# Retention attention with tile relative rotation and decay, a state carried by a matmul, and head values written by column-tiled matmuls

**Trace summary.** One profiled execution on the slowest core, in us unless ns is written; L12 is line 12 of the kernel. 1 busy time (PEld: TensorE's weight loads), 2 busy tenths in 40 slices (PEclk: granted clock), 3 DMA queues, 4 the chain that ended last, 5 costly groups with the idle time before them and its releaser, 6 DMA issues.

```text
span 108.2 us, 4058 instructions
## 1 busy us (share of the span) xinstructions
PE 86.8 (80%) x1550; PEld 69.1 (64%) x1550; DVE 84.0 (78%) x290; ACT 80.0 (74%) x254; POOL 51.9 (48%) x86
## 2 busy tenths in 40 slices
PE   6948757995995799969979999882998999375780
PEld 6944435655944795937947959771978997142560
DVE  5559899699689448998999969574353999997760
ACT  4021699997799499999999999998033679998950
POOL 8624825034422602263298528100048799987800
PEclk9999999999999759999999999999999999955559
DMA  1889311101001000110100201000000000111133
GB/s 49 183 277 331 80 44 33 28 0 39 15 0 30 24 0 6 30 25 0 30 24 12 52 6 30 25 6 0 6 0 0 0 6 0 48 51 48 48 97 97
DMA packets 8819, 4.82 MB, mean 45 GB/s; under 512 B 1377, under 2 KB 8545, under 8 KB 8801
## 3 DMA queue, kind: packets, MB, share of 16 engines
q1 hardware_dynamic: 8800, 4.58, 15.6%
HBM read 2.47 MB, written 1.05 MB: 33 GB/s over the span
## 4 chain that ended last, share of the span: by engine, by line
DVE 25%; PE 20%; issue 20%; ACT 19%; POOL 5%; DMA 4%; SPq 2%; DVEq 0%; ACTq 0%; POOLq 0%
ACT VX L449 10%; PE pA L938 5%; PE pQ L880 5%; DMA K<-consts 4%; ACT KX L436 4%; PE pY L949 3%; DVE T L592 3%; DVE st L753 2%; DVE ZC L768 2%; ACT QG L460 2%; POOL H L392 2%; DVE SC L630 1%; ACT SG L423 1%; DVE VD L604 1%; DVE mv L757 1%
## 5 line engine op out<-in xcount | busy, mean ns | idle before, releaser
L449 ACT COPY VX<-VD 32x64 f32<-32x64 f32 x128 | 30.9, 241 | 3.7 <-DVE VD L604 0.8
L319 POOL TENSOR_TENSOR QK<-T 128x256 f32<-128x256 f32 x16 | 11.8, 737 | 23.3 <-DVE T L592 23.3
L938 PE MATMUL pA<-QG,KX 128*128 128x128 f32 x128 | 18.0, 288 | 1.7 <-ACT KX L436 1.2
L938 PEld LDWEIGHTS pA<-QG,KX 128*128 128x128 f32 x128 | 16.4, 201 | 2.4 <-issue 2.4
L880 PE MATMUL pQ<-Wqkv,HT 128*128 128x384 f32 x32 | 14.1, 528 | 1.7 <-DMA Wg<-wgate 1.7
L638 DVE TENSOR_TENSOR AM<-pA,K 128x512 f32<-128x512 f32 x16 | 10.9, 680 | 4.9 <-PE pA L938 4.9
L436 ACT ACTIVATE KX<-pK,K 128x256 f32<-128x256 f32 x32 | 12.6, 476 | 0.2
L460 ACT COPY QG<-pR 32x256 f32<-32x256 f32 x28 | 10.1, 362 | 2.0 <-PE pR L912 1.4
L949 PEld LDWEIGHTS pY<-AM,VX 128*32 128x32 f32 x512 | 6.1, 114 | 8.3 <-issue 3.5
L949 PE MATMUL pY<-AM,VX 128*32 128x32 f32 x512 | 7.6, 200 | 3.9 <-ACT VX L449 2.2
L959 PE MATMUL pY<-QG,SC 128*32 128x32 f32 x512 | 10.0, 227 | 0.0
(11 more groups left out here) (128 smaller groups left out, 201.2 us busy)
## 6 DMA issues: line engine op xcount, KB each, us to landing
X<-x SPq DMA_DIRECT2D x8, 128.0 KB, 4.2
VB<-VD SPq DMA_DIRECT2D x32, 32.0 KB, 1.9
out<-OUT SPq DMA_DIRECT2D x7, 128.0 KB, 1.8
K<-consts SPq DMA_DIRECT2D x1, 430.5 KB, 4.6
Wmod<-wmod SPq DMA_DIRECT2D x1, 256.0 KB, 4.4
Wqkv<-wqkv SPq DMA_DIRECT2D x1, 192.0 KB, 3.4
Wmod<-wmod SPq DMA_DIRECT2D x1, 128.0 KB, 2.3
out<-OUT SPq DMA_DIRECT2D x2, 64.0 KB, 1.7
```

The lines of the kernel that those rows point to most:

```text
L319: pool.tensor_tensor(QK[:, g % 2, i, :], T1[:, n % 2, :], T2[:, n % 2, :], ALU.add)\
L449: act.copy(VX[L * j:L * j + L, b, m::NJ, :, D * j:D * j + D], src[L * m:L * m + L, :, :, D * j:D * j + D]).then_inc(vx_ready, 1)
L938: ins = pe.matmul(pA[n % 2][:, P * m:P * m + P], KX[:, b, NJ * i + m, :, :].rearrange("p j s -> p (j s)"), QG[:, b, :, t], start=True, sto ...
```

**Starting point.**

| what | value |
|---|---|
| time, median of 3 runs | 110.37 us |
| the profiled execution, its span | 108.2 us |
| PE, DVE, ACT, POOL busy | 86.8, 84.0, 80.0, 51.9 us |
| first scores of the 8 passes start at | 15.65, 26.66, 36.04, 44.21, 51.95, 59.23, 65.65, 71.46 us |
| PE idle for ACT's values (L449), whole span | 2.2 us in 2 waits |
| ACT copies of values, VX<-VD (L449) | 128 copies, 30.9 us busy, 241 ns each |
| ACT copies of queries, QG<-pR (L460) | 28 copies, 10.1 us busy, 362 ns each |
| DVE scan (L630), copy (L624) and product (L626) for the states, each | 760, 753, 612 ns |
| granted clock of PE, 36 to 42 us | 0.72 |

**Reference program.**

```python
q, k, v = jnp.split(x @ w_qkv.T, 3, axis=-1)            # 16 heads of 8
q, k = _rope_xpos(q, k, T)      # q * (cos * scale) + rot(q) * (sin * scale); k has 1 / scale
mask[h, t, s] = gamma[h] ** (t - s) if t >= s else 0    # gamma = 1 - 2 ** (-5 - h)
scores = einsum('bhtd,bhsd->bhts', q, k) * 8 ** -0.5 * mask
y = einsum('bhts,bhsd->bhtd', scores, v)
yn = groupnorm_over_8_channels_and_all_tokens(y) * gn_weight + gn_bias
out = (silu(x @ w_gated.T) * yn) @ w_proj.T
...
x = x + ga * out
h = _layernorm(x) * (1 + cb) + sb
x = x + gb * (int8_quantized_matmul(h) + bias)
```

**Change tried.** The rotation and decay tables are now relative to the start of a tile of 128 tokens and hold both rotation and decay, so the same table serves every tile; the value product with the decay (`decay_v`) becomes a copy, and the output product (`decay_y`) a copy on ACT. The states at the chunk starts of a tile are prefix sums: the values are laid out by DMA (`prefix_v`) so that chunk m lies in the blocks m to 3, and one matmul with a constant matrix (`carry`) rotates and decays the state of the tile before and adds it to all five blocks. The scan, its copy and its table `DEC` are gone. The block values `VX` come from 32 matmuls of 32 columns per pass (`project_heads_v`), which are copied by 4 copies on ACT. The queries are transposed into the bank of the keys, copied once by ACT and spread by 4 DMAs on the queue of SyncE. The layer norm of groups 2 to 7 moves from DVE to POOL (`center`), and the gate projection to the end of the pass. A cut of the diff (removed lines that stand in the code above are left out):

```diff
-WIDTHS = dict(ident=P, ropec=TILES * 2 * D, ropes=TILES * 2 * D, mask=P, qdec=L, vdec=H, jmask=NJ, kmask=L,
-              decay=SLOTS, heads=P)
+WIDTHS = dict(ident=P, ropec=2 * C, ropes=2 * C, carry=P, mask=L, kmask=L, jmask=NJ, heads=P)
...
+    freq = (np.float32(1.0) / np.float32(10000.0) ** (half / np.float32(D))).astype(np.float64)
+    step = ((half + 0.4 * D) / (1.4 * D)).astype(np.float64) ** (1.0 / 512.0)
+    growth = gamma[:, None] * step[None, :]
...
+    def frame(fn, sign):
+        return fn(p[:, None] * freq[None, :])[:, None, :] * growth[None] ** (sign * p[:, None, None])
...
+    carry = np.zeros((H, 2, D // 2, H, 2, D // 2))
+    for h in range(H):
+        for i in range(D // 2):
+            cos, sin, by = np.cos(P * freq[i]), np.sin(P * freq[i]), growth[h, i] ** P
+            carry[h, 0, i, h, 0, i] = carry[h, 1, i, h, 1, i] = by * cos
+            carry[h, 1, i, h, 0, i] = by * sin
+            carry[h, 0, i, h, 1, i] = -by * sin
     head_of = p // D
...
+        "ropec": np.concatenate([scale * table(cq, cq), table(ck, ck)], axis=1),
+        "ropes": np.concatenate([scale * table(-sq, sq), table(-sk, sk)], axis=1),
+        "carry": carry.reshape(P, P),
+        "mask": np.arange(L)[None, :] >= (p % L)[:, None],
+        "kmask": (head_of % NJ)[:, None] == (np.arange(L) // D)[None, :],
...
-        VX = sb("VX", [P, 2, NC, NG, L])
-        VB = sb("VB", [P, 2, GT, NJ, C])
+        VX = sb("VX", [P, 2, NC * NG, NJ, D])
+        VB = sb("VB", [P, 2, NJ, GT, C])
         AM = sb("AM", [P, 3, NJ * P])
-        KV = sb("KV", [C, 2, L, SLOTS])
-        SC = sb("SC", [C, 2, L, SLOTS])
-        DEC = sb("DEC", [C, L, SLOTS])
+        SC = sb("SC", [C, 4, BLOCKS, L])
...
-            def spread_v(g):
+            def prefix_v(g):
                 b = g % 2
                 sp.wait_ge(vd_ready, GT * (g + 1))
                 if g >= 2:
-                    sp.wait_ge(kv_psum, g - 1)
+                    sp.wait_ge(kv_psum, GT * (g - 1))
                 for m in range(NJ):
                     rows = slice(L * m, L * m + L)
-                    sp.dma_start(VB[rows, b, :, m, :], VD[rows, b, :, :]).then_inc(vb_loaded[b], 16)
+                    sp.dma_start(VB[rows, b, m:NJ].rearrange("p k i c -> p k (i c)"),
+                                 VD[rows, b].rearrange("p i c -> p (i c)")[:, None, :].to_broadcast([L, NJ - m, GW]))\
+                        .then_inc(vb_loaded[b], 16)
+            def spread_q(g):
+                b = g % 2
+                sp.wait_ge(qt_ready, g + 1)
+                if g == 0:
+                    sp.wait_ge(qg_zeroed, 1)
+                if g >= 2:
+                    sp.wait_ge(y_psum, g - 1)
+                for q in range(NG):
+                    rows = slice(L * q, L * q + L)
+                    sp.dma_start(QG[rows, b, q, :], QT[rows, b, :]).then_inc(qg_loaded[b], 16)
+            spread_q(0)
             sp.wait_ge(vb_zeroed, 1)
-            for g in range(GROUPS):
-                spread_v(g)
+            prefix_v(0)
+            for g in range(1, GROUPS):
+                spread_q(g)
+                prefix_v(g)
...
+            def center(g):
+                pool.wait_ge(ln1_rstd, g + 1)
+                pool.wait_ge(ht_psum, g - 1)
+                for i in range(GT):
+                    n = GT * g + i
+                    pool.tensor_scalar(XN[:, g % 2, i, :], X[:, n, :], mv1[:, n, 0:1], rs1[:, n:n + 1],
+                                       ALU.subtract, ALU.mult).then_inc(xn_ready, 1)
...
-            def spread_v(g, chunks=range(NJ)):
+            def spread_v(g):
                 b = g % 2
-                act.wait_ge(vx_zeroed, 1)
...
+                act.wait_ge(vj_psum, g + 1)
+                if g == 0:
+                    act.wait_ge(vx_zeroed, 1)
+                if g >= 2:
+                    act.wait_ge(y_partial, GT * (g - 1))
+                for j in range(NJ):
+                    rows = slice(L * j, L * j + L)
+                    act.copy(VX[rows, b, :, j, :], pH[rows, GW:2 * GW].rearrange("p (k e) -> p k e", e=D))\
+                        .then_inc(vx_ready, 1)
+            def keep_q(g):
+                act.wait_ge(kt_psum, g + 1)
+                if g >= 2:
+                    act.wait_ge(qg_loaded[g % 2], 16 * NG * (g // 2))
+                act.copy(QT[:, g % 2, :], pK[:, 0:GW]).then_inc(qt_ready, 1)
+            def keep_y(g):
+                act.wait_ge(y_psum, g + 1)
+                if g < EARLY:
+                    act.wait_ge(g_psum, g + 1)
+                act.copy(Y[:, GW * g:GW * g + GW], pY[:, 0:GW]).then_inc(y_ready, 1)
             norm_in(0)
             norm_in(1)
-            spread_v(0, range(NJ // 2))
+            spread_v(0)
+            keep_q(0)
             spread_k(0)
-            gate_in(0)
-            spread_v(0, range(NJ // 2, NJ))
-            gate_in(1)
-            spread_q(1)
+            keep_q(1)
             norm_in(2)
             spread_k(1)
             spread_v(1)
-            gate_in(2)
+            keep_y(0)
+            gate_in(0)
             norm_in(3)
             for g in range(1, GROUPS):
                 if g + 1 < GROUPS:
-                    spread_q(g + 1)
+                    keep_q(g + 1)
                     spread_k(g + 1)
                     spread_v(g + 1)
-                if g + 2 < EARLY:
-                    gate_in(g + 2)
+                keep_y(g)
+                if g < EARLY:
+                    gate_in(g)
                 if g + 3 < GROUPS:
                     norm_in(g + 3)
...
-                dve.tensor_tensor(T1[:, n % 2, :].rearrange("p (a h d) -> p a h d", a=2, h=H),
...
+                dve.tensor_tensor(T1[:, n % 2, :], ps[:, 0:2 * C], const["ropec"], ALU.mult).then_inc(rope_parts, 1)
+                by_half = lambda u: u.rearrange("p (h r i) -> p h r i", r=2, i=D // 2)
+                dve.tensor_tensor(by_half(T2[:, n % 2, :]), by_half(ps[:, 0:2 * C])[:, :, ::-1, :],
+                                  by_half(const["ropes"]), ALU.mult).then_inc(rope_parts, 1)
+            def keep_v(g, i):
                 b, n = g % 2, GT * g + i
-                ps = pQ[n % 2]
                 if i == 0 and g >= 2:
                     dve.wait_ge(vb_loaded[b], 16 * NJ * (g // 2))
-                    dve.wait_ge(vx_ready, NJ * NJ * (g - 1))
...
+                dve.tensor_copy(VD[:, b, i, :], pQ[n % 2][:, 2 * C:3 * C]).then_inc(vd_ready, 1)
+            def states(n):
+                dve.wait_ge(kv_psum, n + 1)
+                if n >= 4:
+                    dve.wait_ge(y_psum, n // GT - 1)
+                dve.tensor_tensor(SC[:, n % 4], pR[:, 0:BLOCKS * L].rearrange("p (k e) -> p k e", e=L),
+                                  const["kmask"][:, None, :].to_broadcast([C, BLOCKS, L]), ALU.mult)\
                     .then_inc(states_ready, 1)
             def mask_scores(n):
                 dve.wait_ge(a_psum, n + 1)
                 if n >= 3:
                     dve.wait_ge(y_partial, n - 2)
-                dve.tensor_tensor(AM[:, n % 3, :].rearrange("p (m t) -> p m t", m=NJ),
-                                  pA[n % 2][:].rearrange("p (m t) -> p m t", m=NJ),
-                                  const["mask"][:, None, :].to_broadcast([P, NJ, P]), ALU.mult).then_inc(a_ready, 1)
+                dve.tensor_tensor(AM[:, n % 3, :].rearrange("p (m t) -> p m t", t=L),
+                                  pA[n % 2][:].rearrange("p (m t) -> p m t", t=L),
+                                  const["mask"][:, None, :].to_broadcast([P, NJ * NG, L]), ALU.mult)\
+                    .then_inc(a_ready, 1)
...
-            dve.wait_ge(consts_loaded, 16)
-            dve.tensor_copy(DEC[:], const["decay"][:, None, :].to_broadcast([C, L, SLOTS])).then_inc(mod_step, 1)
...
-                pe.matmul(pQ[n % 2][:, 0:3 * C], HT[:, g, P * i:P * i + P], Wqkv[:], start=True, stop=True)\
+                tokens = HT[:, g, P * i:P * i + P]
+                pe.matmul(pQ[n % 2][:, 0:2 * C], tokens, Wqkv[:, 0:2 * C], start=True, stop=True)
+                pe.matmul(pQ[n % 2][:, 2 * C:3 * C], tokens, Wqkv[:, 2 * C:3 * C], start=True, stop=True)\
                     .then_inc(qkv_psum, 1)
-            def q_spread(g):
...
+            def project_heads_v(g):
+                pe.wait_ge(ht_ready, min(g + 2, GROUPS))
+                if g >= 1:
+                    pe.wait_ge(vx_ready, NJ * g)
+                values = Wqkv[:, 2 * C:3 * C].rearrange("c (q j e) -> c j q e", q=NG, j=NJ)
+                for k in range(NC):
+                    for j in range(NJ):
+                        ins = pe.matmul(pH[L * j:L * j + L, GW + L * k:GW + L * k + L], HT[:, g, L * k:L * k + L],
+                                        values[:, j], start=True, stop=True, skip_group_check=True)
+                ins.then_inc(vj_psum, 1)
             def project_gate(g):
-                pe.wait_ge(ht_ready, max(g + 1, 2))
-                if g >= 1:
-                    pe.wait_ge(g_ready, g)
```

(132 more changed lines are left out.)

80 lines of the change are left out of this document (16 added, 64 removed).

**Forecast.** The prediction took TensorE to carry most of the attention loop. First scores near 17.3 us and a 62.9 us loop end near 80.2 us, 3 us later: 110.4 + 3 = 113.4 us; predicted 113.2 us, range 108.5 to 117.

**Effect.** Run time went up by 6.1%.

| kernel | time, median (all runs) | ratio to the kernel before, 95% interval |
|---|---|---|
| before | 110.4 us (109.28 to 111.73) | |
| after | 117.02 us (116.22 to 118.27) | 1.0606 [1.0499, 1.0712] |

The change makes the kernel slower by 6.6 us. It lies 3.8 us above the forecast of 113.2 us, just above the top of its range (117.0 us). The profiled execution of the kernel after took 117.45 us, with a span of 115.3 us against 108.2 us.

A forecast was written before the change was run, and what follows sets the result against it.

The forecast's parts named there:

- ACT and VectorE would leave the path: Attention loop: with ACT's sixteen copies per pass cut to four and VectorE relieved, both fit well inside a pass.
- A steady pass of 8.3 us: Attention loop: a full TensorE pass takes about 7.9 us without waits, 8.3 us with short waits.
- 6.1 us of old work: Steady pass: TensorE work kept from before, the 6.69 us pass with a 0.60 us wait counted inside it.
- 1.1 us for the head values: Steady pass: 32 further column-tiled matmuls, priced like the state products of the same shape at 1.17 us, less slight overlap.
- 0.7 us for two carries: Steady pass: two new 160-column carry matmuls add 0.3 to 0.38 us each, scaled from a 384-column projection of 0.91 us.
- 0.4 us of short waits: Steady pass: short TensorE waits between states, mask and products raise it from 7.9 to 8.3 us.
- The first scores near 17.3 us: First pass: queries go through a PSUM copy, four DMA issues and a 1.9 us landing, starting later than 15.65 us.
- a loop of 62.9 us: First scores to residuals: 6 x 8.3 + 11.4 + 1.7 = 62.9 us, against 61.6 us before.
- the tail is the same: After the loop: nothing changes, so a loop ending 3 us later gives 110.4 + 3 = 113.4 us.
- 6.4 + 5.0 = 11.4 us: Passes 6 and 7, with no projection ahead of them, take about 6.4 and 5.0 us.
- The other side: Early four passes drop to 7.9 us, later ones hide added matmuls: 107.5 us; chance 0.20 of faster by over 1%.

**Why the prediction was right in direction and too low.**

**The main cause.** The kernel went from 110.4 to 117.02 us (ratio 1.0606) because the attention loop became bound by TensorE's own work, of which the change adds more than the waits it removes, and because the first pass starts late behind a DMA. Two undone parts show it. With the queries of pass 0 spread by VectorE copies instead of DMA the kernel took 114.58 us (ratio 1.0278). With the head values of passes 1 to 7 made by ScalarE copies instead of 32 matmuls per pass it took 113.71 us (1.0273). With both it took 111.17 us, the median of seven runs from 108.03 to 112.55 us, so the two give back at least 5.9 of the 6.6 us lost; the ratio of its two lowest runs, 0.9835, would give back all of it.

**ACT and VectorE would leave the path: right.** ACT's busy time fell from 80.0 to 55.1 us and DVE's from 84.0 to 66.4 us. Reading the timelines from the first scores to the residuals, PE's printed waits inside the loop shrank from 8.6 us (0.81 + 1.20 + 1.94 + 1.06 + 0.60 + 0.18 + 0.26 + 0.47 + 2.06) to 1.15 us. This gain of 7.4 us is real, and it is spent on added work: the loop without these waits went from 53.0 to 63.6 us.

**A steady pass of 8.3 us: near the measured 8.03 us by luck, with its terms wrong.** The forecast was 6.1 us of old work, 1.1 us for the head values, 0.7 us for two carries and 0.4 us of short waits.

- The old work was 6.69 us. The forecast took a wait of 0.60 us off it that lies ahead of the pass and not in it.
- The head values took 0.61 us from their start to the next one's, and not 1.1 us.
- The carries were put at 0.3 to 0.38 us each by their columns and took 0.47 us. With 32 columns in place of 160 a carry still took 0.34 us, so scaling a matmul by its columns alone misses its fixed part.
- The chunk products, now made tile by tile, were put at nothing more and cost 0.26 us more (2 x 0.36 against 0.46 us).
- The states are now read packed instead of with a stride of 9 elements, which the forecast overlooked: the state products fell from 1.10 to 0.73 us. With a stride of 5 put back they took 1.10 us again, and the kernel 124.41 us.
- The short waits did not occur.

Measured, the pass is 6.69 + 0.61 + 0.94 + 0.26 - 0.37 us and about 0.1 us less in other rows, 8.03 us. Over the whole loop the same terms give 7 x 0.61 + 16 x 0.47 + 8 x 0.26 - 8 x 0.37 = 10.9 us of added work, against the 10.6 us found above. A spell of low clock weighed on both kernels: in the kernel before it lay at 36 to 40 us, where the second scores of a pass took 1.91 us instead of 1.06 us.

**The first scores near 17.3 us: the mechanism was right, and they came 1.9 us later.** They started at 19.19 us. In two traces with the same start work but no low clock in the load phase they started at 17.46 and 17.30 us, which is the forecast; with copies in place of the DMA, 15.27 us. The path through DMA costs 2.1 us. The other 1.8 us go with matmuls at a granted clock of 0.73 between 6 and 12 us. That spell showed in three of seven traces of kernels with the new attention and not in the one trace of the kernel before, so it is open whether the change brings it.

**The steps that failed: a loop of 62.9 us "and the tail is the same", all at full clock and without a wait for a DMA.** The loop lasted 64.76 us, and two terms of the forecast were too small.

- PE's idle wait for the queries was counted once, as a delay. It costs a second time: behind 3.98 us of idleness the first four matmuls of scores took 2.05 us, and pass 0 took 10.50 us, where the forecast has 8.7 us with its gate projection. With matmuls of zeros in that wait the scores took 1.16 us, pass 0 8.82 us and the kernel 115.11 us.
- The last two passes were put at 6.4 + 5.0 = 11.4 us. They took 6.37 + 6.41 = 12.8 us, of which 1.15 us is a wait for the DMA of the last values. It stands behind the DMAs of the last queries on one queue, whose issues for the two take from 73.24 to 79.39 us.

Passes 1 to 5 came out 1.3 us under the forecast in sum. So with the filled wait the loop of 62.70 us agrees with the forecast of 62.9 us only because these 1.3 us and 1.0 us too much in the last two passes nearly cancel. From kernel before to kernel after, the span grew by 3.5 us up to the first scores, 3.2 us in the loop and 0.4 us behind it; the forecast had 1.7, 1.3 and 0.

**The other side (early passes shrink to 7.9 us, added matmuls hide in old waits, 107.5 us): did not happen.** Passes 1 to 3 took 8.5 to 8.6 us between first scores, with the gate projection. Only passes 0 and 1 are shorter than before (10.5 and 8.6 against 11.0 and 9.4 us). PE ran without a wait from pass 1 to pass 6, so there was nothing left to hide in, and from pass 2 on each pass is longer than before, pass 4 for instance 8.05 against 7.28 us.

**Still open.** How a carry's fixed 0.34 us divides was not measured, nor whether the low clock between 6 and 12 us comes more often with the new kernel than with the old one: only one trace of the kernel before is at hand.

**What to carry to other kernels.**

Before work is moved from a busy engine to TensorE, sum TensorE's own rows over one pass, without its waits. Here the steady pass of 6.69 us was all TensorE work, with 0.60 us of wait ahead of it; the change added 1.8 us, won back 0.4 us by a packed operand, and had no more than the waits to hide in. Check for every wait whether it lies inside the stretch that is summed. Price a small matmul from a row of its own shape and layout, not by its columns. And give the first use of a buffer in the pipeline its own, shorter path: a DMA that hides completely in a steady pass is all latency in front of the first, and it showed again in front of the last, where less work hides it.

**What the runs showed of the hardware.**

- A stride inside an operand of a matmul costs TensorE time in f32. With 32 x 32-column state products the weights at stride 5 took 1.10 us against 0.69 to 0.73 us packed, and a 160-column moving operand at stride 5 took the carry from 0.47 to 0.75 us. Together that was 7.4 us of the kernel's time by the medians, 7.9 us by the ratios.
- 32 column-tiled matmuls of 32 x 32 columns, which are 64 instructions here, take 0.61 to 0.73 us before the next work begins, 10 to 11 ns per instruction.
- A 128-column f32 matmul with two weight loads of 128 columns took 0.22 us in front of a full-width one and 0.31 us in front of column-tiled ones.
- A TensorE wait of 3.85 to 3.98 us was followed by half clock in four of four traces, and not in the one trace with the wait filled (1.16 us for the same scores). Shorter waits are no guarantee: after 1.28 us one trace kept its clock and another lost it for the second scores (1.92 us), and in the kernel before a granted clock of 0.50 followed a wait of 1.94 us, while one of 2.06 us had no such spell behind it.
- A DMA issue on SyncE's queue took 0.58 to 0.62 us for the queries of pass 0, against 0.43 to 0.47 us for the loads at the start. Four of them took 2.51 us, and the last had landed 1.88 us after its own issue began, 3.8 us after the first issue.
